# Second layers of two mixtures of experts, and one dense up product, from split 16-bit operands to f32 operands

## The chip, the cores and the metric

The kernel runs on one core of a Trainium2 chip. The metric is the device time of one execution in microseconds, of which the median over several runs is told. Lower is better.

## The reference, cut to what matters

The program takes `x` and `ctx`, both (4, 512, 256) in f32, and adds four sublayers to `x` one after the other. What matters here, in the reference's own terms (16 token blocks of 128 rows, width D = 256):

```
# sublayer 1: attention by divergence, then a dense MLP (256 -> 1024 -> 256)
h   = layernorm(f_diff, ln_g, ln_b)
mlp = gelu(h @ W1.T + b1) @ W2.T + b2
x   = x + layernorm(mlp + f_diff, ln_g, ln_b)
# sublayer 2: mixture, 8 experts, top 2, hidden 1024
mid  = relu(einsum('nd,edh->neh', t, W1) + b1)
eout = einsum('neh,ehd->ned', mid, W2) + b2
x    = x + (route * eout) @ W_out + b_out
# sublayer 3: attention with 16 heads, x = x + ctx @ Wo + bo
# sublayer 4: mixture, 8 experts, top 1, hidden 512
h = gelu(x @ W1[idx] + b1[idx]);  o = h @ W2[idx] + b2[idx];  x = x + o * score
```

## The kernel before, in words

There is one instruction stream for each engine. All of them are generated by one function, `order(p)`, which calls the same named steps in every stream. `weave(...)` takes one step of each of its generators in turn, `beside(main, (side, rate))` takes `rate` steps of a side for each step of the main one, and `pause(n)` is a step in which a stream does nothing. So the order written in `order` is the order of the instructions in each engine's queue, and waits are on semaphores in that order.

**Batches.** Sublayer 1 runs over four batches b of 512 rows. `rest(b)` normalizes `f_diff`, TensorE transposes it (L811), VectorE evicts it with gain and bias into `UZ` (L1679), and then writes it as an f16 part and an f16 remainder into `HT` (L1685, L1689). `mlp(b)` computes the up product (L870): for each of eight groups of 128 hidden columns, six f16 products of 512 columns (high by high, low by high, high by low, each over two halves of the width). ScalarE applies gelu (L1325). The down product (L881) is already in f32: 8 products of 256 columns for each of four row blocks. The dense up weights are loaded into a staging buffer and split by ScalarE (high part, L1363) and VectorE (low part, L1745): this is `split("a")`.

**Mixtures.** `route` computes which rows go to which tile of 128 rows. Mixture 0 has 39 tiles, mixture 1 has 23. Per tile, GpSimd gathers 128 rows that are already split in f16 (L2252); TensorE transposes them (L1030) and VectorE copies them out (L1937). The up product (L1048) takes, for each group of 128 hidden columns, six f16 products of 128 columns. Mixture 0 has eight such groups per tile (hc_n = 8), mixture 1 has four. ScalarE evicts with relu or gelu into f32 (L1413). VectorE makes the f16 part `mh` (L1945) and the remainder `ml` (L1947). The down product takes, per hidden group, `mh` against high and low weights side by side (L1068, 512 columns) and `ml` against the high weights (L1069, 256 columns). VectorE evicts with two instructions (L1959, L1962), in mixture 1 a third for score and residual (L1968), and GpSimd stores (L2260, L2263). The up product of tile j is woven with the down product of tile j - 1 (mixture 0) or j - 2 (mixture 1), hidden group by hidden group; the last group of a down product has no up product beside it.

**Weights.** The first-layer weights of a mixture are split in chunks of 1024 columns (`split("m")` 16 chunks, `split("n")` 8), and so are the second-layer weights (`split("p")` 16 chunks, `split("o")` 8). Each chunk is loaded by the SP queue into a staging buffer, ScalarE writes the high part (L1363) and VectorE the low part (L1745). The chunks of "m" stand beside batches 2 and 3 of sublayer 1, those of "p" beside the last batch's routing and the first tile, those of "n" and "o" beside the last batch of attention, its tail and its gate.

**Fillers.** `fill` (L805) issues products with the identity whose results are never used; their number is fixed in the code and they stand in TensorE's queue ahead of a wait.

Of the kernel before, what the change touches and what calls it, by code (L numbers as in the profile page):

```python
# [36 lines left out]
P_ORDER = 4, 5, 3, 0, 1, 2, 6, 7, 8, 9, 10, 11, 12, 13, 14, 15  # L37
P_SLOTS = "p0", "p1", "p2", "p3", "p4", "p5", "p6", "w1", "w3", "w4", "p7", "w2", "w5"
P_AT = {i: k for k, i in enumerate(P_ORDER)}
BANK = {i: i for i in range(8)} | {"p0": 0, "p2": 2}  # L40
# [34 lines left out]
class Ring:  # L75
# [3 lines left out]
    def __init__(self, aps, sem, ids, base, total):  # L79
        self.banks = [(aps[i], sem(f"mm_{BANK[i]}"), sem(f"ev_{BANK[i]}")) for i in ids]  # L80
        self.base, self.total, self.at = base, total, 0
# [68 lines left out]
def build(nc, a, out):  # L150
    ctx = ExitStack()
    with ctx:
# [32 lines left out]
        W1x = [WA(f"W1x_{i}", 128, 2 * H0, dt=F16) for i in range(2)]  # L185
# [32 lines left out]
        stage = [MZ.at, MZ.at + 4 * K, MZ.at + 8 * K]  # L218
        Q = [MZ(f"Q{i}", 128, 4, D) for i in (1, 2)]
        HT = [MZ("HT0", 128, 2, 2, S, dt=F16)]  # L220
        XB = MZ("XB", 128, 4, D)
        Q.insert(0, MZ("Q0", 128, 4, D))
        HT.append(MZ("HT1", 128, 2, 2, S, dt=F16))
        gt_at = MZ.at
        G32 = [MZ(f"G32_{i}", 128, S) for i in range(8)]
        MZ.at += 8 * K
# [5 lines left out]
        SR0 = [gz(f"SR0_{i}", 128, CH) for i in range(3)]  # L232

        SR = [FZ(f"SR{i}", 128, CH) for i in range(3)]
        SRS = [nc.alloc_sbuf_tensor_at(f"SRs{i}", [128, CH], F32, offset=o) for i, o in enumerate(stage)]
        lgz, top, idxu = FZ("lgz", 128, NT, E), FZ("top", 128, NT, 8), FZ("idxu", 128, NT, 8)
        lnm = [stats(FZ, f"m{i}", 4) for i in range(2)]
# [7 lines left out]
        SRW = [nc.alloc_sbuf_tensor_at(f"SRW{i}", [128, CH], F32, offset=WA.start + 4 * i * K) for i in range(3)]  # L245
        SRD = [nc.alloc_sbuf_tensor_at(f"SRD{i}", [128, CH], F32, offset=MZ.start + (64 + 4 * i) * K) for i in range(6, 12)]
        SRD.append(nc.alloc_sbuf_tensor_at("SRD12", [128, CH], F32, offset=FZ.start + 12 * K))
        assert FZ.start + 16 * K <= nc.sbuf_usable_end

        class Experts:  # L250


            def __init__(self, L, starts, hc, n, func, b1, b2, te, rings, rows=None):
                self.L, self.hc, self.n, self.func, self.b1, self.b2, self.te = L, hc, n, func, b1, b2, te
                n1, n2 = E * 128, E * D

                def blocks(name, n, os):
                    return [nc.alloc_sbuf_tensor_at(f"{name}{L}_{i}", [128, n], F16, offset=o) for i, o in enumerate(os)]

                self.w1h, self.w1l, self.w2 = (  # L260
                    blocks(name, n, [o + 2 * n * i for o in os for i in range(k)])
                    for name, n, os, k in zip(("w1h", "w1l", "w2_"), (n1, n1, 2 * n2), starts, (hc, hc, hc // 2)))
                w2 = [t[:, :].rearrange("p (e x n) -> p e x n", x=2, n=D) for t in self.w2]
                self.w2h, self.w2l = ([t[:, :, i, :] for t in w2] for i in range(2))
                k = hc // 4 * 2 + 1
# [4 lines left out]
                self.m32 = [rings(f"m32_{L}_{i}", 128, 4, TOK) for i in range(2)]  # L270
                self.mh = [rings(f"mh{L}_{i}", 128, 4, TOK, dt=F16) for i in range(k)]
                self.ml = [rings(f"ml{L}_{i}", 128, 4, TOK, dt=F16) for i in range(k)]
# [17 lines left out]
        E0 = Experts(0, [[MZ.start + (o + d) * K for d in (0, s)] for o, s in ((0, 32), (16, 32), (64, 32))], 8, N0, ACT.Relu, b1m, b2m0, tei0, Split2(  # L290
# [19 lines left out]
        R0 = Routing(0, 2, N0, FZ, XZ, tei0, gi0, di0)  # L310


        GB = [nc.alloc_sbuf_tensor_at(f"GB{b}", [128, 4, 2, D], F32, offset=MZ.start + (32 + 8 * b if b < 2 else 96 + 8 * b) * K) for b in range(NB)]
# [7 lines left out]
        KS = [AT(f"KS{i}", 128, 8, S, dt=F32R) for i in range(2)]  # L321
        VA = [AT(f"VA{i}", 128, 4, NH, 32) for i in range(2)]
# [11 lines left out]
        last_zone = AT.at  # L334
# [18 lines left out]
        HZ1 = Zone(nc, MZ.start + 16 * K, 16 * K)  # L353
        HL1 = HZ1("HL1", 128, 4, 2 * D, dt=F16)
        R1 = Routing(1, 1, N1, HZ1, HZ1, tei1, gi1, di1)
        VA_off = MZ.start + 80 * K
        SR1 = [nc.alloc_sbuf_tensor_at(f"SR1_{i}", [128, CH], F32, offset=VA_off + 4 * K * i) for i in range(2)]
        SR1 += [nc.alloc_sbuf_tensor_at(f"SR1_{i + 2}", [128, CH], F32, offset=last_zone + 4 * K * i) for i in range(4)]
        SR2 = [nc.alloc_sbuf_tensor_at(f"SR2_{i}", [128, CH], F32, offset=VA_off + 4 * K * i) for i in range(4)]
# [4 lines left out]
        E1 = Experts(1, [[o, o + 8 * K] for o in (MZ.start + 32 * K, MZ.start + 48 * K)] + [[MZ.start + 64 * K, last_zone]], 4, N1, ACT.Gelu, b1m1, b2m1, tei1, EZ1,  # L364
# [11 lines left out]
        for name, ids, total in (  # L376
# [4 lines left out]
            ring_of[name] = ids, [uses.get(BANK[i], 0) for i in ids], total  # L381
            for k, i in enumerate(ids):
                uses[BANK[i]] = uses.get(BANK[i], 0) + (total + len(ids) - 1 - k) // len(ids)
# [4 lines left out]
        def cut(hi, lo, src):  # L388
            return [(src[:, c:c + CH], hi[:, c:c + CH], lo[:, c:c + CH]) for c in range(0, hi.shape[1], CH)]
# [29 lines left out]
        def turn(n, k):  # L419
            return [i % k for i in range(n)]  # L420
# [1971 lines left out]
```

## Time and profile before

| what | value |
|---|---|
| median of 3 runs | 1068.06 us (1064.2 to 1073.52) |
| profiled execution, whole | 1065.64 us |
| its span in the trace | 1062.8 us |
| mean granted TensorE clock | 0.921 |
| TensorE products busy | 936.0 us (88%) |
| VectorE busy | 724.8 us (68%) |
| ScalarE busy | 459.8 us (43%) |
| GpSimd busy | 223.5 us (21%) |
| HBM traffic | 92 GB/s over the span |

The whole time of the profiled execution is 2.8 us more than its span. Stages in the trace: sublayer 1 up to about 297 us, routing to about 333 us, mixture 0 to about 560 us, its combination and the attention to about 943 us, last gate and routing to about 979 us, mixture 1 to about 1050 us.

A matmul's record contains its latency; what a product costs in a stream is the distance from one start to the next. In a busy stretch it is read as the length of a merged piece of the chain divided by its count.

### The profile page before, as it was taken

The numbers are of one execution on the slowest core, as the hardware profiler recorded it, in microseconds if no ns is written. First come the engines' busy times: TensorE is split into PE (matmuls) and PEld (weight loads), VectorE is DVE, ScalarE is ACT, GpSimd is POOL, SyncE is SP. The second block draws the span as 40 slices with busy tenths as digits, with TensorE's granted clock in tenths as the row PEclk, the third lists the DMA queues.
The fourth block names the chain that finished last, engine by engine and source line by source line (L and its number), as shares of the span: only waits on it lengthen the run. The fifth ranks groups of instructions, "written<-read, shape, count | busy, mean of one in ns | idle before, by whom it ended". The sixth has DMA issues, their size and how long they took to land.

```text
span 1062.8 us, 19958 instructions
## 1 busy us (share of the span) xinstructions
PE 936.0 (88%) x6592; PEld 578.1 (54%) x6592; DVE 724.8 (68%) x1959; ACT 459.8 (43%) x1022; POOL 223.5 (21%) x198
## 2 busy tenths in 40 slices
PE   5989998997987999999998767888999887886995
PEld 3646667574753887888874523233434333333774
DVE  6473869678688666666654386687677847464896
ACT  4354544333234534343432312346666657631432
POOL 0313311101103334443311001100010011103473
PEclk9989999998988999999999985679999989686998
DMA  9541020026184111111118574523073017333341
GB/s 293 199 165 73 1 80 0 21 60 178 52 265 140 47 52 46 52 52 49 49 32 219 104 180 62 100 32 72 2 129 72 2 44 196 120 119 105 90 124 34
DMA packets 70239, 98.63 MB, mean 93 GB/s; under 512 B 8796, under 2 KB 57183, under 8 KB 67712
## 3 DMA queue, kind: packets, MB, share of 16 engines
q1 hardware_dynamic: 60000, 61.67, 21.5%
q0 software_dynamic: 10144, 35.69, 12.3%
q8 instruction: 60, 0.98, 0.4%
q14 instruction: 35, 0.29, 0.1%
HBM read 71.04 MB, written 27.15 MB: 92 GB/s over the span
## 4 chain that ended last, share of the span: by engine, by line
PE 62%; DVE 21%; DMA 6%; ACT 6%; issue 3%; SPq 0%; POOL 0%; POOLq 0%; ACTq 0%; DVEq 0%
PE pb L1048 13%; PE pb L1068 8%; DVE MX L2050 5%; PE pb L1069 4%; PE pb L1160 4%; PE pb L881 4%; PE pb L870 3%; PE pb L805 3%; PE pb L847 3%; PE pb L834 3%; DMA QS<-qd 3%; PE pb L1184 3%; PE pb L811 2%; PE pb L890 2%; PE pb L1138 2%
## 5 line engine op out<-in xcount | busy, mean ns | idle before, releaser
L2050 DVE TENSOR_REDUCE MX<-pb 128x1 f32<-128x512 f32 x256 | 158.5, 683 | 39.8 <-PE pb L1138 39.5
L1475 ACT ACTIVATE EX<-pb 128x512 f32<-128x512 f32 x256 | 137.0, 599 | 111.9 <-PE pb L1184 111.2
L1413 ACT ACTIVATE m<-pb,b1m 128x128 f32<-128x128 f32 x404 | 115.2, 368 | 160.2 <-PE pb L1048 158.0
L1048 PE MATMUL pb<-xt,w1h 128*128 128x128 f16 x1616 | 155.9, 221 | 3.3 <-DVE xt L1937 2.3
L1068 PE MATMUL pb<-w,mh 128*128 x404 | 149.6, 380 | 4.1 <-DVE ml L1947 3.9
L1048 PEld LDWEIGHTS pb<-xt,w1h 128*128 x1616 | 120.2, 99 | 40.3 <-issue 4.8
L1048 PE MATMUL pb<-xt,w1l 128*128 128x128 f16 x808 | 112.3, 220 | 0.0
L805 PE MATMUL pb<-identh 128*128 128x512 f16 x373 | 99.1, 421 | 12.7 <-DVE identh L1584 7.2
L1069 PE MATMUL pb<-w,ml 128*128 x404 | 110.3, 273 | 0.0
L1138 PE MATMUL pb<-KS,QS 48*128 48x512 f32 x256 | 70.0, 529 | 20.8 <-DVE MX L2050 10.5
L1184 PE MATMUL pb<-QS,KS 49*128 49x512 f32 x256 | 76.6, 504 | 7.9 <-ACT EX L1475 6.1
L1160 PE MATMUL pb<-EX,VA 128*32 128x512 f32 x512 | 81.3, 699 | 1.1 <-ACT OS L1274 1.0
L805 PEld LDWEIGHTS pb<-identh 128*128 128x128 f16 x373 | 37.9, 105 | 63.2 <-issue 18.8
L1947 DVE TENSOR_TENSOR ml<-m,mh 128x512 f16<-128x512 f32 x101 | 69.9, 692 | 3.5
L1945 DVE CAST mh<-m 128x512 f16<-128x512 f32 x101 | 49.5, 490 | 32.1 <-ACT m L1413 32.0
L2252 POOL DMA_INDIRECT xr<-rows,gi x62 | 62.8, 1012 | 38.5 <-DVE gi L1905 17.7
L1138 PEld LDWEIGHTS pb<-KS,QS 48*128 48x128 f32 x256 | 28.8, 209 | 70.1 <-issue 41.2
L2260 POOL DMA_INDIRECT outs<-ob,di x39 | 38.5, 987 | 131.2 <-DVE ob L1962 131.2
L1184 PEld LDWEIGHTS pb<-QS,KS 49*128 49x128 f32 x256 | 32.7, 208 | 58.2 <-issue 38.1
L1048 PEld LDWEIGHTS pb<-xt,w1l 128*128 x808 | 63.3, 99 | 0.2
L881 PE MATMUL pb<-W2f,G 128*128 128x256 f32 x256 | 57.2, 380 | 2.1 <-DVE Q L1703 2.1
L1937 DVE COPY xt<-pb 128x512 f16<-128x512 f16 x62 | 26.2, 423 | 46.2 <-PE pb L1030 46.2
(320 smaller groups left out, 1515.5 us busy)
## 6 DMA issues: line engine op xcount, KB each, us to landing
SR<-in_w1m SPq DMA_DIRECT2D x20, 512.0 KB, 5.5
SR<-in_w2m SPq DMA_DIRECT2D x12, 512.0 KB, 4.9
KS<-kd SPq DMA_DIRECT2D x48, 128.0 KB, 5.6
QS<-qd POOLq DMA_DIRECT2D x18, 256.0 KB, 10.0
kd<-KHL POOLq DMA_DIRECT2D x8, 512.0 KB, 5.4
vd<-VAB POOLq DMA_DIRECT2D x4, 1024.0 KB, 4.3
rows<-HL POOLq DMA_DIRECT2D x8, 512.0 KB, 3.9
GB<-outs SPq DMA_DIRECT2D x8, 512.0 KB, 7.5
```

The source lines that it names most:

```text
L805: pe.matmul(r.ahead().ap[:, 0:S], identh[:, :], identh[:, :].unsqueeze(1).to_broadcast([128, 4, 128]), start=True, stop=True)
L881: ins = pe.matmul(k.ap[:, 0:D], G32[hc][:, t * 128:(t + 1) * 128], W2f[:, hc, :], start=hc == 0, stop=hc == 7)
L1048: ins = pe.matmul(k.ap[:, h4 * TOK:(h4 + 1) * TOK], wt[:, bass.ds(regs[j], 128)], M.xt[j % 2][:, xc, :], start=i == 0, stop=i == 5)
L1068: pe.matmul(k.ap, h, M.w2[hc][:, bass.ds(regs[j] * 4, 2 * D)], start=hc == 0, stop=False)
L1069: ins = pe.matmul(k.ap[:, 0:D], l, M.w2[hc][:, bass.ds(regs[j] * 4, D)], start=False, stop=hc == hc_n - 1)
L1138: pe.matmul(k.ap, QS[b % 3][64 * j:64 * j + 48, s, t * 128:(t + 1) * 128], KS[b % 2][64 * j:64 * j + 48, s, :], start=True, stop=True).the ...
L1160: ins = pe.matmul(box["o"].ap[32 * i:32 * i + 32, :], VA[b % 2][:, kc, 4 * g + i, :], EX[(m + i // 2) % len(EX)][:, i % 2, :], start=kc == ...
L1184: pe.matmul(k.ap, KS[b % 2][64 * j:64 * j + 49, s, kc * 128:(kc + 1) * 128], QS[b % 3][64 * j:64 * j + 49, s, :], start=True, stop=True).t ...
L1413: ins = act.activation(M.m32[x % 2][:, h4, :], k.ap[:, h4 * TOK:(h4 + 1) * TOK], M.func, bias=M.b1[:, bass.ds(reg + 4 * g + h4, 1)], scale ...
L1475: act.activation(EX[m % len(EX)][:, i, :], k.ap, ACT.Exp, scale=0.25).then_inc(k.out, 1)
L1947: v.tensor_tensor(l[:, :, :], m[:, :, :], h[:, :, :], ALU.subtract).then_inc(*c.up(f"mid{L}"))
L2050: v.tensor_reduce(mx[:, t, 2 * s + j:2 * s + j + 1], k.ap, AX.X, ALU.max).then_inc(k.out, 1)
```

## The change: what it does

The down products of both mixtures and the dense up product take f32 operands. In a down product, each hidden group is one f32 product of 256 columns in place of one f16 product of 512 and one of 256. In the dense up product, each group of 128 hidden columns is two f32 products of 512 columns in place of six f16 products of 512.

`HT` is f32 and VectorE writes it in the transposes' eviction, in one instruction per half, without the f16 parts. `mid` is a ring of four f32 buffers that TensorE reads directly. VectorE's instructions L1945 and L1947 are gone; the eviction of a down product is one addition of the bias.

The splits "a", "p" and "o" are gone. The dense up weights are loaded in one transfer (`W1f`), the second-layer weights of a mixture in eight transfers, one per expert, straight to their place. For mixture 0 these are issued by the step `weights`, behind all chunks of the first layer: expert 0 after the first three batches are done, experts 1 to 4 after the fourth, 5 and 6 after the last chunk is split, the bias, and expert 7 after `d01`, which is the last value that the routing writes. For mixture 1 `last_weights` issues them behind `attend_done`. The first down product of a mixture waits until all eight are there. The chunks that are left use rings of five staging buffers (mixture 0) and four (mixture 1). All chunks of mixture 0 that are left after the dense MLP of the last batch now stand ahead of the last batch's routing (`weave(sp)`), where only one of them stood before.

```diff
             for b in range(NB):
-                if b == 2:
-                    next(sp1)
...
-            sp1 = chain(sp1, p["split"]("p"))
             m3 = p["mlp"](NB - 1)
             beside(islice(m3, 8), (pres, 1.0), drain=False)
-            beside(m3, (pres, 2.0), (sp1, 2.0), drain=False)
-            beside(last, (pres, 1.0), (islice(sp1, 21), 1.14), drain=False)
+            beside(m3, (pres, 2.0), (sp, 2.0), drain=False)
+            weave(sp)
+            p["weights"]()
+            beside(last, (pres, 1.0), drain=False)
             p["route"](R0)
-            weave(islice(sp1, 6))
-            ex = p["experts"](E0)
-            next(ex)
-            weave(islice(sp1, 6))
-            weave(islice(ex, 1))
-            weave(sp1)
-            weave(ex)
+            weave(p["experts"](E0))
...
-                              chain(p["split"]("n"), islice(down, 1), pause(6), islice(down, 4), pause(4), islice(down, 4)) if last else nothing()), 1.0 if b else 1.3),
+                              p["split"](1) if last else nothing()), 1.0 if b else 1.3),
...
             p["attend_done"]()
+            p["last_weights"]()
...
+            def weights():
+                w.wait_ge(sem("x1"), NB - 1)
+                down_weights(E0, [0])
+                w.wait_ge(sem("x1"), NB)
+                down_weights(E0, [1, 2, 3, 4])
+                w.wait_ge(*split_done("w_lo", 0, len(splits[0]) - 1))
+                down_weights(E0, [5, 6])
+                load("b2", b2m0[:, :], a["L0_ffn_b2"].rearrange("e d -> (e d)").partition_broadcast(128))
+                w.wait_ge(sem("d01"), 1)
+                down_weights(E0, [7])
...
# TensorE, dense up product
-                    seq = [(W1x[x], i, c) for x, i in ((0, 0), (1, 0), (0, 1)) for c in range(2)]
-                    for n, (wt, i, c) in enumerate(seq):
-                        off = c * H0 + hc * 128
-                        ins = pe.matmul(k.ap, wt[:, off:off + 128], HT[b % 2][:, i, c, :], start=n == 0, stop=n == 5)
+                    for c in range(2):
+                        w.wait_ge(*ht[b][c].ev)
+                        ins = pe.matmul(k.ap, W1f[:, c, hc * 128:(hc + 1) * 128], HT[b % 2][:, c, :], start=c == 0, stop=c == 1)
...
# TensorE, down product of a tile
-                        w.wait_ge(sem(f"mid{L}"), x + 1)
-                        h, l = M.mh[x % len(M.mh)][:, hc % 4, :], M.ml[x % len(M.ml)][:, hc % 4, :]
-                        pe.matmul(k.ap, h, M.w2[hc][:, bass.ds(regs[j] * 4, 2 * D)], start=hc == 0, stop=False)
-                        ins = pe.matmul(k.ap[:, 0:D], l, M.w2[hc][:, bass.ds(regs[j] * 4, D)], start=False, stop=hc == hc_n - 1)
+                        w.wait_ge(*mids[x].ev)
+                        ins = pe.matmul(k.ap[:, 0:D], M.mid[x % len(M.mid)][:, hc % 4, :], M.w2[hc][:, bass.ds(regs[j] * (2 * hc_n), D)],
+                                        start=hc == 0, stop=hc == hc_n - 1)
...
# ScalarE, eviction of the up product
-                        w.wait_ge(sem(f"mid{L}"), max(x - 1, 0))
+                        if x >= len(M.mid):
+                            w.wait_ge(*downs[(x - len(M.mid)) // (hc_n // 4)].mm)
...
# VectorE, eviction of the dense transposes
-                    v.tensor_scalar(z[:, :, cc * 128:(cc + 1) * 128], k.ap.rearrange("p (t n) -> p t n", t=4), pp[:, cc:cc + 1], pp[:, 2 + cc:3 + cc],
-                                    ALU.mult, ALU.add).then_inc(k.out, 1)
...
+                    v.tensor_scalar(HT[b % 2][:, cc, :], k.ap, pp[:, cc:cc + 1], pp[:, 2 + cc:3 + cc], ALU.mult, ALU.add).then_inc(k.out, 1)
...
# VectorE, tiles of a mixture
-                def up(j, gs):
...
-                        v.tensor_copy(h[:, :, :], m[:, :, :]).then_inc(*c.up("v"))
-                        w.wait_ge(*c.last)
-                        v.tensor_tensor(l[:, :, :], m[:, :, :], h[:, :, :], ALU.subtract).then_inc(*c.up(f"mid{L}"))
...
-                    v.scalar_tensor_tensor(out=M.ob[j % 3][:, :], in0=k.ap[:, 0:D], scalar=1.0 / WS, in1=M.b2[:, bass.ds(reg, D)],
-                                           op0=ALU.mult, op1=ALU.add).then_inc(*c.up("v"))
-                    w.wait_ge(*c.last)
-                    v.scalar_tensor_tensor(out=M.ob[j % 3][:, :], in0=k.ap[:, D:2 * D], scalar=1.0 / WS, in1=M.ob[j % 3][:, :],
-                                                 op0=ALU.mult, op1=ALU.add).then_inc(k.out, 1)
+                    v.tensor_tensor(M.ob[j % 3][:, :], k.ap[:, 0:D], M.b2[:, bass.ds(reg, D)], ALU.add).then_inc(k.out, 1)
```

## Rows read from the trace of the kernel before

**Rows 1.** Page, part 1: busy us of each engine, share, instructions
```profile
PE 936.0 (88%) x6592; PEld 578.1 (54%) x6592; DVE 724.8 (68%) x1959; ACT 459.8 (43%) x1022; POOL 223.5 (21%) x198
```

**Rows 2.** Stretches: us, busy PE, PEld, DVE, ACT, POOL, clock, DMA share, GB/s
```profile
50.00:105.00 55.00, 50.13 (x200) 33.54 (x199) 30.45 (x97) 24.96 (x53) 13.72 (x11) 0.94 0.30 115
...
300.00:345.00 45.00, 34.34 (x198) 21.40 (x197) 39.88 (x103) 19.62 (x27) 10.22 (x8) 0.77 0.70 225
...
375.00:550.00 175.00, 174.29 (x2150) 141.07 (x2148) 112.95 (x224) 72.14 (x254) 65.87 (x63) 1.00 0.16 48
```

**Rows 3.** Timeline inside mixture 0, TensorE: start us, length us, what
```profile
420.34 0.38 PE L1068 MATMUL pb<-w,mh 128*128 x1
...
420.55 0.27 PE L1069 MATMUL pb<-w,ml 128*128 x1
...
420.66 0.39 PE L1048 MATMUL pb<-xt,w1h 128*128 128x128 f16 x4
...
421.00 0.38 PE L1068 MATMUL pb<-w,mh 128*128 x1
```

**Rows 4.** Page, part 5: costliest groups, busy us, mean ns, idle before
```profile
L1413 ACT ACTIVATE m<-pb,b1m 128x128 f32<-128x128 f32 x404 | 115.2, 368 | 160.2 <-PE pb L1048 158.0
...
L1947 DVE TENSOR_TENSOR ml<-m,mh 128x512 f16<-128x512 f32 x101 | 69.9, 692 | 3.5
L1945 DVE CAST mh<-m 128x512 f16<-128x512 f32 x101 | 49.5, 490 | 32.1 <-ACT m L1413 32.0
```

**Rows 5.** Timeline inside mixture 1, VectorE: the same instruction of two following tiles
```profile
1009.95 0.42 DVE L1959 SCALAR_TENSOR_TENSOR ob<-pb,b2m 128x256 f32<-128x256 f32 x1
...
1012.81 0.42 DVE L1959 SCALAR_TENSOR_TENSOR ob<-pb,b2m 128x256 f32<-128x256 f32 x1
```

**Rows 6.** Page, part 5: the dense down product, in f32
```profile
L881 PE MATMUL pb<-W2f,G 128*128 128x256 f32 x256 | 57.2, 380 | 2.1 <-DVE Q L1703 2.1
```

**Rows 7.** Chain of waits in sublayer 1, start us, length us, what
```profile
87.50 1.72 PE pb L834 x4
...
204.91 5.18 PE pb L870 x24
...
217.88 13.83 PE pb L881 x64
...
268.80 1.68 PE pb L934 x16
```

**Rows 8.** Timeline, weight loads and products where f16 gives way to f32
```profile
281.11 0.17 PEld L985 LDWEIGHTS pb<-M,oh 128*128 128x128 f16 x4
```

**Rows 9.** Timeline, TensorE at the same place
```profile
281.24 0.17 PE L986 MATMUL pb<-Mc,oh 128*128 128x8 f16 x1
281.26 0.46 PE L881 MATMUL pb<-W2f,G 128*128 128x256 f32 x1
```

**Rows 10.** Chain of waits, batches 0 and 1, VectorE's splits
```profile
60.50 1.13 DVE W1x L1745
...
67.11 0.77 DVE HT L1685 x2
...
157.49 4.13 DVE HT L1685 x2
161.64 3.32 DVE HT L1689 x2
```

**Rows 11.** Chain of waits, from the last batch to the first down product
```profile
296.72 1.14 DVE w1l L1745
...
315.69 1.22 DVE w L1745
...
329.02 0.19 DVE d L1919
...
341.40 2.88 PE pb L805 x8
```

**Rows 12.** Chain of waits, behind the attention's end
```profile
947.49 1.22 DVE w L1745
```

More of the change, by code:

```diff
@@ L231, in build @@
         VAB = gz("VAB", 128, 4, NH, 32)
[L232 to L237, printed above, removed]
+        SR = [FZ(f"SR{i}", 128, CH) for i in range(5)]
         XZ = Zone(nc, SZ.start, 16 * K)
@@ L254, in __init__ @@
                 self.L, self.hc, self.n, self.func, self.b1, self.b2, self.te = L, hc, n, func, b1, b2, te
[L255 to L265, printed above, removed]
+                self.step = hc * D
+                self.w1h, self.w1l = ([nc.alloc_sbuf_tensor_at(f"{name}{L}_{i}", [128, E * 128], F16, offset=os[i // hc] + 256 * E * (i % hc))
+                                       for i in range(2 * hc)] for name, os in (("w1h", starts[0]), ("w1l", starts[1])))
+                w2 = nc.alloc_sbuf_tensor_at(f"w2_{L}", [128, E * self.step], F32, offset=starts[2])
+                self.w2 = [w2[:, i * D:i * D + (E - 1) * self.step + D] for i in range(hc)]
+                self.w2e = [w2[:, e * self.step:(e + 1) * self.step] for e in range(E)]
                 width, dt = ((2 * D, F16), (2 * D + 2, F32))[L]
@@ L463, in nop, with skip_split @@
             return iter(())
-        def skip_split(tag):
-            yield from pause(1 + 2 * len(splits[tag][0]))
+        def skip_split(L):
+            yield from pause(1 + 2 * len(splits[L]))
         def order(p):
@@ L542, in order @@
             p["attend_done"]()
+            p["last_weights"]()
             weave(islice(tails[NB - 1], 8))
-            beside(chain(tails[NB - 1], gates([NB - 1])), (down, 0.3), drain=False)
+            weave(chain(tails[NB - 1], gates([NB - 1])))
             p["route"](R1)
-            ex = p["experts"](E1)
-            next(ex)
-            weave(down)
-            weave(ex)
+            weave(p["experts"](E1))
             p["finish"]()
@@ L647, in split, with down_weights, last_weights @@
                     yield
-                    if i + ahead < len(chunks):
-                        fetch(i + ahead)
+                    if i + n < len(chunks):
+                        fetch(i + n)
                     yield
-            def experts(M):
-                yield
-                if M.L == 0:
-                    yield
-                    b2 = a["L0_ffn_b2"].rearrange("e d -> (e d)")
-                    for half, i in ((1, 2), (0, 13)):
-                        w.wait_ge(*lo_token("p", i))
-                        load("b2", b2m0[:, half * CH:half * CH + CH], b2[half * CH:half * CH + CH].partition_broadcast(128))
+            def down_weights(M, es):
+                for e in es:
+                    load(f"w2{M.L}", M.w2e[e], a[f"w2m{M.L}"][:, e * M.step:(e + 1) * M.step])
+            def weights():
[8 more added lines that the diff above has]
+                down_weights(E0, [7])
+            def last_weights():
+                down_weights(E1, [0, 1])
+                w.wait_ge(bO.banks[0][2], bO.base[0] + 4 * (NB - 1))
+                down_weights(E1, [2, 3])
+                w.wait_ge(*split_done("w_lo", 1, len(splits[1]) - 1))
+                down_weights(E1, [4, 5, 6, 7])
             def combine(b):
@@ L1312, in rest @@
                 yield from pause(2 + RP)
-                T.skip(2)
+                ht[:] = T.take(), T.take()
                 yield
@@ L1735, in kv, with split @@
                     yield
-            def split(tag):
-                chunks, bufs, turns = splits[tag]
+            def split(L):
+                chunks, bufs = splits[L], staged[L]
                 yield
```

274 lines of the change are left out of this document (90 added, 184 removed).

## Prediction

> **What bounds the kernel now.** I read the page's busy times first: TensorE 936 us of the span, VectorE 725 us [rows 1]. A share of the span says nothing of a single stage, so I read the table by stretches next. From 375 to 550 us, inside mixture 0, TensorE's products fill 174.3 of 175 us at the full clock (2.4 GHz), VectorE 113, ScalarE 72 [rows 2]. That stage is TensorE's alone: VectorE's splits of the hidden values cost 119.4 us over the kernel [rows 4], and none of it is on the path. From 300 to 345 us TensorE has only 34 of 45 us and a mean clock of 0.77, while VectorE has 40 [rows 2]: there VectorE leads. In sublayer 1 the chain alternates between the two.
>
> Then I read the timeline inside mixture 0 for the cost of one hidden group. From one L1068 to the next is 0.66 us: 0.21 for the 512-column product, 0.11 for the 256-column one, and 0.34 for six up products, so 0.056 us each [rows 3]. Eight groups and four transposes of 0.056 make 5.5 us per tile. In mixture 1 the same VectorE instruction of two tiles stands 2.86 us apart [rows 5]; four groups of 0.66 and the transposes' 0.22 give 2.86, so TensorE bounds this one too.
>
> **What an f32 product costs.** The dense down product is already in f32 with 256 columns. It has 4 batches x 4 row blocks x 8 groups = 128 products and 256 records [rows 6]: two records a product. A run of 64 records takes 13.83 us, 0.216 each [rows 7], so 0.432 us a product. It replaces 0.216 + 0.109 = 0.325. That is **+0.107 us per hidden group**.
>
> For 512 columns, four records in 1.72 us are two products of 0.86 [rows 7]; 24 f16 products of 512 columns take 5.18 us, 0.216 each [rows 7]. A dense up group goes from 6 x 0.216 = 1.30 to 2 x 0.86 = 1.72: **+0.424 us**.
>
> **The weight load in front of it.** Products of 8 columns are short enough to show the load: f16 loads follow each other at 25 ns (four in 0.17 us, the last of them 0.096 long) [rows 8], f32 records at 1.68 / 16 = 0.105 us [rows 7]. An f32 load cannot hide behind a 0.056 us up product. The trace has one such change: an f16 product starts at 281.24, the f32 record behind it at 281.26 and is 0.46 long instead of 0.38 [rows 9 and 6], so it stood 0.08 us for its weights behind a product that gave 0.025 of cover: 0.11 in all. Behind an up product the cover is 0.056, so I take 0.110 - 0.056 = **0.054 us** at each change from f16 to f32. Its bounds are 0 (the load is drawn further ahead) and 0.08 (as measured). The second record's load and the next f16 load lie under 0.216 us records.
>
> The order in the queue is up group, down group in turn; the last down group follows another down group. So a tile of mixture 0 has 7 such changes, one of mixture 1 has 3.
>
> **The sum, part by part.**
> - *Mixture 0.* A woven tile: 8 x 0.107 + 7 x 0.054 = 1.234 us. 38 of them and a last one of 8 x 0.107: **+47.7**.
> - *Mixture 1.* 4 x 0.107 + 3 x 0.054 = 0.59; 21 woven tiles and two of 0.43: **+13.2**.
> - *Dense up.* 32 groups x 0.424 = +13.6, all in stretches where TensorE leads. VectorE loses from its path the two "a" chunks (the one at 60.50 and a like one, 2.3 us) and batch 0's conversion (2.1 us, from 67.11), but TensorE sits idle only 4.9 of 55 us there [rows 10, 2]: -4.0. In batch 1 the conversion is 4.13 + 3.32 = 7.45 us of the chain [rows 10], yet TensorE waits behind it only 2.1 us [rows 6]: -2.1. In batches 2 and 3 it lies under the 64 f32 records [rows 7]: nothing. **+7.5**.
> - *Into mixture 0.* Three more chunks (12 of 16 were done, as one stood at 296.72) now stand ahead of the last batch's statistics, 3 x 1.22 = +3.7; the data are there, since their loads wait only for chunks five earlier. Gone from the path are the chunk at 315.69 (-1.1) and those around the first two tiles (chunks of 1.22 us between the first gather and the second tile's up product, which I take to hold the path less than twice: -2.0) [rows 11]. **+0.6**, with bounds -3 and +6.
> - *Into mixture 1.* Two chunks, at 947.49 and one like it, lie between the attention's last products and the gate's statistics: -2.4 [rows 12]. Four more stand on ScalarE and VectorE in the last batch of attention; at most 4 us of them are on the chain, I take 1.6. **-4.0**, with bounds -7 and 0.
> - *The ends.* Each mixture's last tile loses one eviction of 0.42 us [rows 5]: **-0.9**.
>
> Costed at nothing: 119.4 us of VectorE's splits, under TensorE [rows 4]. ScalarE's new wait, for the down product two tiles back: it ended a tile's time before, and ScalarE has 72 of 175 us [rows 2]; queued behind it are only the next evictions. SP's queue gives eight transfers in place of sixteen chunks, of the same bytes. Behind its wait on `d01` stand only the loads of the combination, 220 us later; those of mixture 1 stand ahead of the last gate's rows, behind a wait that is met long before. GpSimd's queue is not touched.
>
> Sum: 47.7 + 13.2 + 7.5 + 0.6 - 4.0 - 0.9 = +64.1. The profiled execution took 1065.6 us, so **1130 us**. It lies 2.4 us below the median of 1068.06; I leave the forecast at 1130.
>
> **Rivals.**
> 1. *The weight load hides.* If the first f32 load is drawn ahead of more than one product, the 38 x 7 + 21 x 3 = 329 changes cost nothing: -17.8, 1112 us. Against it: the 0.46 us record [rows 9]. For it: that is a single place, at the end of a run of tiny products. The Trainium skill, "TensorE: Matmul & The Clock Gate", section "The mechanism", says that the array has a 64-deep reorder window and pulls a weight load to the background buffer ahead of products in flight. By that rule the loads would hide; the trace agrees only for one product ahead. Chance 0.17.
> 2. *Mixture 0 waits for its weights.* The first down product now needs all eight experts. Expert 7 is issued at `d01`, 329.2 us [rows 11]. Six experts and the bias are 7.3 MB; from 297 us on at the stretch's 225 GB/s [rows 2] they last until about 330, expert 7 until 335. The filler ends at 344.3 [rows 11]. So 9 us are in hand. At two thirds of that rate the last weights come at 353, 9 us late, and the half clock behind the idle time adds some 3: 1142 us. Chance 0.07.
> 3. *Shorter tiles*, on the other side: the saved VectorE time shows, and the kernel gets faster. Its place is the down product, and it needs an f32 product that costs one record, 0.216 us: -0.109 x 404, -14 for the dense part, +17.8 for changes, and the small terms, 1015 us. The point where it turns is 0.27 us a product. The 256 records of 128 products [rows 6] say 0.43. Chance 0.02.
> 4. *The transitions give more*: both at their good bounds, another -7, and the dense up product half hidden, another -4: 1119 us. Chance 0.12.
>
> The forecast itself has 0.62. **Range 1110 to 1142**: down to rival 1 with its own spread, up to rival 2, which also holds a change that costs 0.08 us (329 x 0.026 = +8.6) with the transitions' bad bounds in part. What differs by less than 1% (about 11 us) can't be told from no change. Faster by over 1%: 0.02; within it: 0.01; slower: 0.97.
>
> **What would show each step.** In mixture 0 the tiles are 6.7 us apart (6.35 if the load hides), in mixture 1 3.45. The down product's line has 808 records, 0.216 apart, and one in two (but for the last group of a tile) is 0.05 longer. A dense up group takes 1.72 us. VectorE is busy at least the splits' 119 us less. Weight splits are gone between 329 and 340 us, and nothing waits for the weights' transfers. The prediction is wrong if the tiles stay at 5.5 us, if one product leaves one record, or if the first down product waits for a transfer.

## The result

The changed kernel takes **1121.46 us** (median of 10 runs, 1110.16 to 1125.57), the kernel before 1067.05 us in 10 runs beside it (1061.7 to 1077.28). The ratio is **1.048**, with a 95% interval of 1.0428 to 1.0531. The execution profiled took 1123.13 us, against a forecast of 1130 made for the execution before of 1065.64. Ratios are formed from runs in the chip's faster state alone, which leaves out four of the twelve runs of experiment 3 (1073.41 to 1076.76 us).

The page of the changed kernel, parts 1 and 5 (busy time, share of the span, instructions; then groups by line with busy time, mean ns of one, and idle time ahead of them):

```profile
PE 1002.6 (89%) x6528; PEld 645.4 (58%) x6528; DVE 539.4 (48%) x1653; ACT 434.7 (39%) x996; POOL 218.3 (19%) x198
...
L995 PE MATMUL pb<-w,mid 128*128 x808 | 246.4, 402 | 0.1
L1337 ACT ACTIVATE mid<-pb,b1m 128x128 f32<-128x128 f32 x404 | 115.5, 369 | 234.1 <-PE pb L979 234.1
...
L1859 DVE TENSOR_TENSOR ob<-pb,b2m 128x256 f32<-128x256 f32 x62 | 26.3, 425 | 281.3 <-PE pb L995 281.3
...
L995 PEld LDWEIGHTS pb<-w,mid 128*128 128x128 f32 x808 | 127.9, 191 | 4.3 <-issue 0.3
...
L802 PE MATMUL pb<-HT,W1f 128*128 128x512 f32 x128 | 58.7, 608 | 0.0
```

VectorE lost 185 us of busy time and TensorE gained 67 (against [rows 1]). The mixtures have 39 x 8 + 23 x 4 = 404 down products, which leave 808 records (L995): two a product, as in the dense layer [rows 6]. Ahead of them TensorE's idle time is 0.1 us in all.

The stretches of the changed kernel (start:end us; length; busy time and instructions of PE, PEld, DVE, ACT, POOL; granted clock; DMA share; GB/s) answer to [rows 2]:

```profile
50.00:105.00 55.00, 51.35 (x198) 34.62 (x197) 28.65 (x108) 26.44 (x62) 13.74 (x11) 0.97 0.31 115
300.00:352.00 52.00, 38.18 (x230) 24.28 (x228) 28.72 (x109) 5.91 (x13) 8.73 (x8) 0.84 0.54 209
355.00:600.00 245.00, 245.00 (x2467) 206.63 (x2467) 27.81 (x75) 84.27 (x292) 77.22 (x73) 1.00 0.13 39
1031.00:1110.00 79.00, 78.86 (x814) 68.44 (x815) 26.32 (x63) 27.47 (x93) 37.72 (x38) 0.98 0.32 93
```

In mixture 0 (355:600) TensorE has 245.00 of 245 us, while VectorE falls from nearly two thirds of the time to 11%. The stage was TensorE's before, and the relief of VectorE buys next to nothing there (under 3 us, taken apart below).

**Where the time went.** I took the same instructions as marks in both traces (start of the last four writes of `X` in sublayer 1, first down product of mixture 0, first multiplication of the combination on ScalarE, last output copy of the third attention batch, first up product of mixture 1, end) and compared the distances, in us. The forecast's 47.7 and 13.2 for the mixtures stand here less one eviction of 0.42 us each, its term for the ends:

| stage | before | after | difference | forecast |
|---|---|---|---|---|
| to the last `X` of sublayer 1 | 295.1 | 302.5 | +7.4 | +7.5 |
| from there to the first down product | 49.0 | 49.1 | +0.1 | +0.6 |
| mixture 0, up to the combination's first multiplication | 223.4 | 267.7 | +44.3 | +47.3 |
| combination and attention, three batches | 291.1 | 300.7 | +9.6 | 0 |
| last batch, gate, into mixture 1 | 120.6 | 110.9 | -9.7 | -4.0 |
| mixture 1 and the end | 83.5 | 90.4 | +6.9 | +12.8 |

The fourth row is no effect of the change, as the next section shows. Without it the differences add up to +49; 4.8% of 1067 is 51.

### The profile page after: what moved, and what is told of

It is laid out like the page before. It is cut to its first block, busy times and chain, and to the rows that moved or that the text cites. A ratio compares the mean times of both kernels' runs of the same rounds, so it can differ in the third digit from the quotient of the medians.

```text
span 1121.3 us, 19352 instructions
## 1 busy us (share of the span) xinstructions
PE 1002.6 (89%) x6528; PEld 645.4 (58%) x6528; DVE 539.4 (48%) x1653; ACT 434.7 (39%) x996; POOL 218.3 (19%) x198
## 4 chain that ended last, share of the span: by engine, by line
PE 68%; DVE 18%; ACT 5%; DMA 4%; issue 3%; POOL 0%; SPq 0%; POOLq 0%; ACTq 0%; DVEq 0%
PE pb L995 17%; PE pb L979 12%; PE pb L812 5%; PE pb L802 5%; DVE MX L1935 4%; PE pb L1088 4%; PE pb L747 3%; PE pb L1112 3%; PE pb L770 3%; PE pb L783 3%; PE pb L1066 2%; PE pb L821 2%; PE pb L1036 1%; DMA QS<-qd 1%; ACT EX L1397 1%
## 5 line engine op out<-in xcount | busy, mean ns | idle before, releaser
L995 PE MATMUL pb<-w,mid 128*128 x808 | 246.4, 402 | 0.1
L1337 ACT ACTIVATE mid<-pb,b1m 128x128 f32<-128x128 f32 x404 | 115.5, 369 | 234.1 <-PE pb L979 234.1
L1859 DVE TENSOR_TENSOR ob<-pb,b2m 128x256 f32<-128x256 f32 x62 | 26.3, 425 | 281.3 <-PE pb L995 281.3
L995 PEld LDWEIGHTS pb<-w,mid 128*128 128x128 f32 x808 | 127.9, 191 | 4.3 <-issue 0.3
L741 PE MATMUL pb<-identh 128*128 128x512 f16 x373 | 89.9, 392 | 10.9 <-DVE identh L1507 7.1
L1088 PE MATMUL pb<-EX,VA 128*32 128x512 f32 x512 | 83.7, 726 | 1.1 <-ACT OS L1204 1.0
L741 PEld LDWEIGHTS pb<-identh 128*128 128x128 f16 x373 | 35.9, 100 | 57.6 <-issue 12.0
L2137 POOL DMA_INDIRECT xr<-rows,gi x62 | 60.2, 970 | 35.1 <-issue 17.9
L802 PE MATMUL pb<-HT,W1f 128*128 128x512 f32 x128 | 58.7, 608 | 0.0
L812 PEld LDWEIGHTS pb<-W2f,G 128*128 128x128 f32 x256 | 48.4, 190 | 7.9 <-issue 1.4
```

The lines of the kernel that those rows point to most:

```text
L741: pe.matmul(r.ahead().ap[:, 0:S], identh[:, :], identh[:, :].unsqueeze(1).to_broadcast([128, 4, 128]), start=True, stop=True)
L802: ins = pe.matmul(k.ap, W1f[:, c, hc * 128:(hc + 1) * 128], HT[b % 2][:, c, :], start=c == 0, stop=c == 1)
L812: ins = pe.matmul(k.ap[:, 0:D], G32[hc][:, t * 128:(t + 1) * 128], W2f[:, hc, :], start=hc == 0, stop=hc == 7)
L995: ins = pe.matmul(k.ap[:, 0:D], M.mid[x % len(M.mid)][:, hc % 4, :], M.w2[hc][:, bass.ds(regs[j] * (2 * hc_n), D)], start=hc == 0, stop=hc ...
L1088: ins = pe.matmul(box["o"].ap[32 * i:32 * i + 32, :], VA[b % 2][:, kc, 4 * g + i, :], EX[(m + i // 2) % len(EX)][:, i % 2, :], start=kc == ...
L1337: ins = act.activation(M.mid[x % len(M.mid)][:, h4, :], k.ap[:, h4 * TOK:(h4 + 1) * TOK], M.func, bias=M.b1[:, bass.ds(reg + 4 * g + h4, 1 ...
```

## Experiments

**1. Both kernels once more.** The combination and three batches of attention took 9.6 us more in the changed kernel, although the diff touches nothing there: either the memory's layout moved, or executions differ. No edit in either run.

> The kernel before, unaltered, for a second profile. In the two profiles so far, the stretch from the combination's first multiply to the end of attention batch 2 took 291.1 us before and 300.6 us after, with no instruction changed in it. Theory A (it is spread between executions): this profile differs from 291.1 by some us. Theory B (the moved KS and VA buffers cost it): it is 291 within 1 us again. The other stages repeat within 1 us: 215 us of mixture 0 from its first down product, 37.5 us from the last output copy of attention to the first up product of mixture 1, 83.6 us from there to the end.

> The changed kernel, unaltered, for a second profile. Theory A (spread): the stretch from the combination's first multiply to the end of attention batch 2 differs from 300.6 us by some us. Theory B (layout): 300.6 within 1 us. The tiles of mixture 0 are 6.75 us apart and of mixture 1 3.46 us, as in the first profile, in either.

Measured: 1058.31 us for the kernel before, 1107.52 us for the changed one. The stretch was 288.3 us in the first and 288.1 us in the second, where the first pair of traces has 291.1 and 300.7. The same program spreads over 12.5 us there, so the +9.6 is chance between executions; most of it comes in steps (the third batch takes 59.3 or 63.5 us, the first one 76, 79 or 83 us). All other distances stayed within 3 us of the first pair.

The granted clock goes with these steps. The third batch, from the last output copy of the second batch to its own, in the kernel before and in the changed one (columns as in [rows 2]):

```profile
799.20:858.60 59.40, 52.38 (x307) 20.46 (x307) 50.12 (x112) 37.05 (x72) 0.00 (x0) 0.96 0.15 33
```

```profile
856.40:920.00 63.60, 57.28 (x307) 21.89 (x307) 50.04 (x112) 37.07 (x72) 0.00 (x0) 0.88 0.15 31
```

Each engine has the same number of instructions; the clock is 0.96 in one and 0.88 in the other. In the eleven traces of this document the whole stretch takes 288.1 us at a mean clock of 0.91 at one end and 300.6 us at 0.86 at the other. Why one execution is granted less clock there than another is open. It shows in whole runs too: the two runs of the changed kernel at 1110 us have 0.947, those from 1121 us up 0.929 to 0.934.

The first row of the table is less certain than it looks. The four traces of kernels with the sublayer as before reach the mark at 293.3 to 295.1 us, the six with the changed kernel's sublayer at 299.8 to 306.3, so its +7.4 could have come out between +5 and +13.

**2. The dense up product alone**, taken from the kernel before:

```diff
-                    seq = [(W1x[x], i, c) for x, i in ((0, 0), (1, 0), (0, 1)) for c in range(2)]
-                    for n, (wt, i, c) in enumerate(seq):
...
+                    for c in range(2):
+                        w.wait_ge(*ht[b][c].ev)
+                        ins = pe.matmul(k.ap, W1f[:, c, hc * 128:(hc + 1) * 128], HT[b % 2][:, c, :], start=c == 0, stop=c == 1)
...
-            sp0 = p["split"]("a")
```

> The kernel before with only the dense up product in f32: W1 loaded in one transfer, no split of it, HT written in f32 by the transposes' eviction (behind it one tiny memset gives the signal that the old conversion gave). Both mixtures as before. Theory (the forecast's term): +13.6 us of products, -4.0 and -2.1 of VectorE's path: +7.5 us, 1074.5 us, ratio 1.007; the last batch's x is written at 302.5 us in place of 295.1. Rival (VectorE led sublayer 1, the products are hidden): 1067 us, 295 us.

Measured: 1080.38 us (6 runs, 1071.92 to 1084.32), ratio **1.0103** (1.0052 to 1.0153), +11 us with an interval of 6 to 16, which holds the +7.5 expected. The last four writes of `X` begin at 302.3 us, 7.2 later than before and beside the full change's 302.5. So the whole term of the sublayer is this product's. The dense up product (L864) in the chain of waits (start us, length us, what):

```profile
95.09 1.72 PE pb L864 x4
...
100.29 6.87 PE pb L864 x16
```

Four records of 512 columns are one group of two f32 products and take 1.72 us, as the other f32 product in [rows 7] had given; the next four groups take 6.87, 1.72 each.

**3. Mixture 1's down product alone**, from the kernel before: f32 operands, weights in eight transfers, split "o" gone; mixture 0 and the dense layer as before:

```diff
+                        if L:
+                            w.wait_ge(*mids[x].ev)
+                            ins = pe.matmul(k.ap[:, 0:D], M.mid[x % 4][:, hc % 4, :], M.w2f[hc // 2][:, bass.ds(regs[j] * 4 + hc % 2 * D, D)],
+                                            start=hc == 0, stop=hc == hc_n - 1)
...
-                              chain(p["split"]("n"), islice(down, 1), pause(6), islice(down, 4), pause(4), islice(down, 4)) if last else nothing()), 1.0 if b else 1.3),
+                              p["split"]("n") if last else nothing()), 1.0 if b else 1.3),
```

> The kernel before with only mixture 1's second layer in f32: its weights straight to their place in eight transfers behind the attention's end, no split of them, down product in f32, one eviction. Theory A (the chunks of the second layer beside the last attention batch and the gate were on the path for some 10 us, as the two profiles say: 37.5 us against 33.4 us behind the last output copy, and 5.6 us less in the two quarters before): -9.7 us there, +6.75 us in the mixture: -3 us, 1064 us, ratio 0.997. Theory B (as forecast, -4.0 us there): +2.8 us, 1070 us, ratio 1.003. Rival C (products as forecast, +12.8 us, the profile of before was unlucky): 1070 to 1076 us.

Measured: 1070.74 us (12 runs) beside 1072.33 us of before (17 runs), ratio **0.9936** (0.9895 to 0.9978). That ratio leaves out four of the twelve runs, and they are its longer ones; the means of all runs (1069.0 and 1072.6 us) give 0.997, with an interval of 0.992 to 1.001 by my own estimate. So the times alone show no sure gain, but they do rule out the loss of +8.8 us (0.8%) that my own terms for this part add up to (+12.8 - 4.0). The stages are clearer. The last batch of attention with the gate takes 111.0 us here (before 120.6), mixture 1 takes 90.4 (before 83.5): -9.6 + 6.9 = -2.7 us. The two stages together take 201.4 us here and 201.2 to 201.4 in the two traces of the changed kernel, against 203.6 to 204.5 in the three traces that have the old mixture 1: a gain of 2 to 3 us. The other distances are those of before within the spread of experiment 1.

**4. The down product in one block behind which the up products stand**, in both mixtures of the changed kernel. This leaves one change from f16 to f32 in a tile, not seven or three:

```diff
-                    weave(ups, downs)
+                    weave(downs)
+                    weave(ups)
```

> The changed kernel, with TensorE's order in a tile altered: one up group, then all groups of the down product, then the other up groups, in place of up and down in turn. Theory (the f32 weight load is not covered by a 0.056 us product, 0.056 us at each change from f16 to f32): changes per tile fall from 7 to 1 in mixture 0 and from 3 to 1 in mixture 1, so 38 x 6 x 0.056 + 21 x 2 x 0.056 = -15.1 us: 1106 us, tiles 6.41 us and 3.34 us apart. Rival (the longer records are an artefact, or the loss stands at any mixture of the two types): tiles stay at 6.75 us and 3.46 us, 1121 us.

Measured: 1119.37 us (4 runs), ratio 1.0483 (1.0423 to 1.0543): no gain, and mixture 0 takes 267.6 us. A miss. The timeline shows why (start us, length us, engine, line, op, out<-in, count, idle before):

```profile
430.92 0.39 PE L979 MATMUL pb<-xt,w1h 128*128 128x128 f16 x4
431.14 0.28 PE L979 MATMUL pb<-xt,w1l 128*128 128x128 f16 x2
431.57 0.69 PE L995 MATMUL pb<-w,mid 128*128 x2 [0.15 <-issue]
```

The last up product starts near 431.2 and the block at 431.57, some 0.37 us later, with no other engine to wait for. TensorE's sequencer had begun the load of tile j + 2's expert register 0.35 us before (430.85) and was 0.458 us in it. In the woven order two f32 records of 0.216 us stand just ahead of this tile's first short products, and no gap shows; in the block order all that stands there is short, which is my reading of why the load comes through. The gap took nearly all of the six changes' 0.34 us. The waits of TensorE's weight loads between 380 and 580 us (us in total, times, longest) show it in 27 tiles:

```profile
PEld pb L995 <- issue: 8.7, 27, 0.4
```

In mixture 1, where a register load stands only at every few tiles, most tiles came down from 3.46 to 3.35 us, and those at a load went up to 3.58 to 4.23.

**5. The first layer's last chunks beside the routing**, as the kernel before has them, in the changed kernel:

```diff
+            beside(last, (pres, 1.0), (sp, 1.14), drain=False)
             weave(sp)
             p["weights"]()
-            beside(last, (pres, 1.0), drain=False)
```

> The changed kernel with the last five chunks of mixture 0's first layer given back to their old place: beside the last batch's normalization and routing, in VectorE's idle stretches there, not ahead of it; the weights' transfers behind them as before. Theory (in the changed kernel five chunks of 1.14 us stand on VectorE's path from 304.15 to 309.83 us): 3 to 5 us less up to the first up product, 1117.5 us. Rival (the chunks come to stand at other places of the same path): within 1 us of the changed kernel.

Measured: 1117.2 us (4 runs), ratio 1.0408 (1.0359 to 1.0457), against 1.048 (1.0428 to 1.0531): 7 parts in a thousand less, but the intervals overlap. From the last `X` to the first down product it is 44.7 us instead of 49.1, and 44.5 and 43.6 in experiments 6 and 7, which hold this edit too. The changed kernel's chain of waits shows what went:

```profile
302.48 1.67 DVE X L1624 x4
304.15 5.68 DVE w1l L1654 x5
309.83 1.32 DVE stm L1480 x4
```

Five chunks stood between `X` and its statistics. In this run one chunk is there:

```profile
308.01 1.14 DVE w1l L1654
309.15 1.32 DVE stm L1480 x4
```

The profiled execution gained little in all: its `X` was written 3.8 us later than the changed kernel's, since its first dense up product already came 3.7 us later, ahead of any instruction that the edit moves.

**6. Both edits.**

> Both of the last edits together: the down product of a tile in one block, and the five chunks beside the routing. If the two are independent: -15.1 - 4 = -19 us against the changed kernel, 1102 us, ratio 1.033 to the kernel before. Rival (the block's gain depends on ScalarE's evictions, which the first tiles lack): less than the sum by 2 us or more.

Measured: 1109.88 us (4 runs), ratio 1.0359 (1.0317 to 1.04). A miss as well: 1102 was expected. The interval overlaps that of experiment 5, and mixture 0 still takes 267.8 us. Of the 7.4 us between the profiled executions of experiments 5 and 6, 3.6 lie ahead of the last `X` and 3.0 in the combination and attention, where the two kernels are the same. The block adds nothing that can be measured.

**7. Experiment 6 with the register load behind the block**, where 16 f32 records of 0.216 us stand ahead of it:

```diff
-                    if L == 0 and j + 2 < M.n:
-                        regs[j + 2] = entry(mybir.EngineType.PE, M.te[0], j + 2, (E - 1) * 128)
                     weave(downs)
+                    if L == 0 and j + 2 < M.n:
+                        regs[j + 2] = entry(mybir.EngineType.PE, M.te[0], j + 2, (E - 1) * 128)
-                    weave(ups)
                     if L == 1 and j < M.n and j % REGS == REGS - 1:
                         regs.update(entries(mybir.EngineType.PE, M.te[0], j + 1, min(REGS, M.n - j - 1), (E - 1) * 128))
+                    weave(ups)
```

> As block_and_beside, but TensorE's register load for a later tile's expert (and in mixture 1 the one for six tiles) stands behind the down block, not ahead of it. In down_in_one_block the tiles of mixture 1 came 0.11 us closer, as 2 changes of 0.056 us say, but those of mixture 0 stayed at 6.77 us: between the last up product before the block (431.20) and the first of the block (431.57) stand 0.37 us, in which the sequencer ends a register load of 0.46 us that began at 430.85. Theory (the gap is that load, no longer run off under other work): tiles of mixture 0 at 6.41 us, of mixture 1 at 3.34 us without the longer ones (4.24, 3.57, 3.91) at the reloads, 13 to 15 us less than block_and_beside: 1096 us, ratio 1.023. Rival (f32 weight loads cost the same in one block, or ScalarE's evictions come too late): tiles stay at 6.77 us, 1110 us.

Measured: 1100.53 us (4 runs, 1096.88 to 1104.69), ratio **1.024** (1.0194 to 1.0286), below experiment 6's and clear of it by an interval. VectorE's evictions of the down product show the tiles of mixture 0:

```profile
423.43 0.42 DVE L1860 TENSOR_TENSOR ob<-pb,b2m 128x256 f32<-128x256 f32 x1 [3.52 <-PE pb L995]
429.84 0.42 DVE L1860 TENSOR_TENSOR ob<-pb,b2m 128x256 f32<-128x256 f32 x1 [3.52 <-PE pb L995]
436.25 0.42 DVE L1860 TENSOR_TENSOR ob<-pb,b2m 128x256 f32<-128x256 f32 x1 [3.52 <-PE pb L995]
```

6.41 us a tile, 0.34 less than the changed kernel's 6.75. That is six changes of 0.056. Mixture 0 took 255.9 us instead of 267.7. Only the place of the register loads differs from experiment 6, whose tiles take 6.77 us as those of experiment 4 do: the register load was the reason of the miss.

**8. Mixture 1 alone, with this order** (experiment 3, down product in one block, register loads behind it).

> As mixture1_only (0.9936 of the time before), with mixture 1's down products in one block per tile and the register loads behind it. Theory: 21 x 2 x 0.056 = 2.4 us less than mixture1_only, tiles 3.34 us apart: ratio 0.991 to 0.992, so faster than both kernels. Rival (the order costs elsewhere, as ScalarE's evictions wait for ring buffers): 3.46 us tiles or longer ones at the reloads, ratio 0.993 to 0.995.

Measured: 1067.61 us (12 runs) beside 1073.62 (17 runs), ratio **0.9964** (0.9931 to 0.9996). The stage did shrink: tiles of 3.35 us, 89.0 us to the end instead of 90.4. That is 1.4 us where 2.4 were expected. The ratio doesn't show it: it lies above both what I had expected and the rival, and its interval overlaps that of experiment 3. 1.4 us is less than 12 runs of this kernel can tell. Its interval ends just below 1; which of the two versions is better is open.

## Why the prediction was right, and where its terms were not

**The price of an f32 product** (+0.107 us a group) and **the price of the change from f16 to f32** (+0.054) held. Mixture 0's tiles of the changed kernel (VectorE's evictions; then TensorE inside a tile):

```profile
425.16 0.42 DVE L1859 TENSOR_TENSOR ob<-pb,b2m 128x256 f32<-128x256 f32 x1 [5.99 <-PE pb L995]
431.90 0.42 DVE L1859 TENSOR_TENSOR ob<-pb,b2m 128x256 f32<-128x256 f32 x1 [5.99 <-PE pb L995]
```

```profile
426.57 0.65 PE L995 MATMUL pb<-w,mid 128*128 x2
427.06 0.39 PE L979 MATMUL pb<-xt,w1h 128*128 128x128 f16 x4
427.29 0.28 PE L979 MATMUL pb<-xt,w1l 128*128 128x128 f16 x2
427.40 0.43 PE L995 MATMUL pb<-w,mid 128*128 x1
```

Tiles stand 6.74 to 6.75 us apart (5.50 + 1.234 = 6.73 by the forecast; two places have 7.10 and 6.39, which average the same). A hidden group is 427.40 - 426.57 = 0.83 us: two records of 0.216, six up products of 0.056, and 0.06 left over. The record at 427.40 is 0.43 us long where one behind an f32 record is 0.38, and its successor comes 0.27 us behind instead of 0.216. TensorE's weight load for it began at 427.34, with the last up product and not before:

```profile
427.34 0.30 PEld L995 LDWEIGHTS pb<-w,mid 128*128 128x128 f32 x2
```

**Rival 1** (the load hides, tiles of 6.35 us) fell at this line, and experiment 7 confirms the size of the term: fewer changes, less time, at 0.056 each. The rule of the Trainium skill behind it, a pull-ahead of weight loads past products in flight ("TensorE: Matmul & The Clock Gate", section "The mechanism"), is borne out here for one product only. The same page, section "Weight-path perf modes — Fast Weight Load (FWL) and DoubleRow", says that the fast load is off for FP32 inputs. The traces fit it, with 0.025 us a load in f16 [rows 8] and 0.105 in f32 [rows 7], though no run here shows that this is the reason.

**Mixture 0, +47.3 forecast, +44.3 measured.** Two things of the kernel before were not in the sum. Its tiles were not all 5.50 us: at four places, six tiles apart, two following tiles took some 5.81 and 5.57 us, with smaller excesses beside them 1.7 us in all, while the changed kernel has none of it. The timeline of before at one of them:

```profile
368.90 2.36 POOL L2284 TENSOR_TENSOR X<-X,bc 128x1024 f32<-128x1024 f32 x1
...
369.44 2.12 DVE L1945 CAST mh<-m 128x512 f16<-128x512 f32 x1 [0.78 <-ACT m L1413]
...
372.54 0.39 PE L1068 MATMUL pb<-w,mh 128*128 x1 [0.22 <-DVE ml L1947]
```

While GpSimd adds to `X`, VectorE's cast takes 2.12 us instead of 0.42, `ml` is late, and TensorE waits 0.22 us. And the first tile took 6.1 us from its first down product to its eviction in both kernels, where +1.2 was forecast. TensorE's start of its first two down groups, before:

```profile
344.07 0.63 PE L1068 MATMUL pb<-w,mh 128*128 x1
...
345.30 0.38 PE L1068 MATMUL pb<-w,mh 128*128 x1
```

The first group took 1.23 us instead of 0.66 (mean granted clock 0.68 from 340 to 345 us), and the eviction stood behind a copy of transposes in VectorE's queue, 1.00 us after the last product's start where the changed kernel has 0.51: 0.6 and 0.5 us that a steady tile doesn't have. 47.3 - 1.7 - 1.2 = 44.4. In the second execution of the kernel before, the first group took 0.66 us and the eviction came 1.5 us behind, after a weight split, both splits of hidden values and two copies; the sum was 6.1 again.

**Mixture 1, +12.8 forecast, +6.9 measured: the term that was most off.** The step that failed is "TensorE bounds this one too", read from two neighbouring tiles [rows 5]. Those tiles were right: 2.86 us before and 3.46 after (3.45 forecast). The stage was not made of such tiles alone. The waits of TensorE in mixture 1 before (waiting line <- releaser: us in total, times, longest), and the row of the page of before that had already said for both mixtures what the forecast put at nothing (3.9 us of idle time ended by `ml`):

```profile
PE pb L1068 <- DVE ml L1947: 2.1, 3, 1.1
PE pb L1030 <- issue: 1.3, 3, 0.5
PE pb L1048 <- issue: 0.5, 1, 0.5
```

```profile
L1068 PE MATMUL pb<-w,mh 128*128 x404 | 149.6, 380 | 4.1 <-DVE ml L1947 3.9
```

and of the changed kernel:

```profile
PE pb L979 <- issue: 0.5, 1, 0.5
```

Six tiles before took 3.24 to 3.63 us, 3.15 us too much in all, where TensorE reloads the expert registers and then finds `ml` late. After the change there are none, and of the waits one is left; my reading is that the longer queued work of 3.46 us a tile covers the reload. The last four distances, with VectorE's splits and three evictions a tile in the chain, came to 9.32 us before, and to 10.14 us now: +0.8 where +2.0 was forecast. The first tile came 1.2 us sooner, where +0.6 was forecast; its two splits and the second eviction, which are gone, would account for that. 12.8 - 3.15 - 1.2 - 1.8 = 6.65. In one sentence: mixture 1 stood on VectorE's splits and on the reloads at its start, at three places and at its end for some 6 us, and the forecast took the stage as TensorE's from start to end. Experiment 3, which changes this part alone, has the same 90.4 us. How much of it is the splits and how much the reloads no run separates.

**Into mixture 1, -4.0 forecast, -9.7 measured**, beyond my bound of -7. The step that failed is the assumption "at most 4 us of them are on the chain", for which no row stood. The eight executions without the split "o" take 110.8 to 113.0 us here (110.9 and 110.8 the changed kernel, 111.0 experiment 3), the three with it 120.1 to 120.6. Of it, 3.3 us went between two output copies late in the last batch, 2.3 from there to its last one, 1.5 up to the last gate's statistics and 2.6 from there to mixture 1's first up product; the first half of the batch kept its time. So the part beside the attention gave 5.6 us where 1.6 was forecast, and the part behind it 4.1 where 2.4 was. The high part of a chunk stands on ScalarE between the exponentials, here in the timeline of before:

```profile
928.28 1.09 ACT L1363 ACTIVATE w<-SR 128x1024 f16<-128x1024 f32 x1
...
932.48 1.06 ACT L1363 ACTIVATE w<-SR 128x1024 f16<-128x1024 f32 x1
```

There a chunk has two places where it can hold the path, 1.1 us on ScalarE and 1.22 on VectorE; that it held the path at both is argued, not shown. The clock moves with it. The last batch's tail before (915:955), in experiment 3 (915:952) and after (970:1012):

```profile
915.00:955.00 40.00, 34.26 (x173) 15.36 (x171) 19.68 (x75) 20.57 (x33) 2.88 (x2) 0.83 0.40 132
```

```profile
915.00:952.00 37.00, 31.86 (x187) 14.60 (x180) 16.64 (x87) 15.38 (x29) 2.89 (x2) 0.94 0.36 126
```

```profile
970.00:1012.00 42.00, 35.39 (x201) 16.05 (x199) 19.96 (x98) 17.01 (x33) 2.89 (x2) 0.93 0.40 148
```

A mean granted clock of 0.83, between the levels of 1.2 and 2.4 GHz, became 0.93 and 0.94. How much of the 9.7 us is chunks and how much is clock I can't separate; no run changed one without the other.

**Dense up, +7.5 forecast, +7.4 measured** (experiment 2: +7.2). In the stretch from 50 to 105 us TensorE is busy for 51.35 of 55 us, hardly more than before [rows 2], and each group costs 1.72 us: the product bounds the stage, and the gains on VectorE were as small as taken. That the two numbers meet within 0.1 us is luck, by the spread of 6.5 us given in experiment 1.

**Into mixture 0, +0.6 forecast, +0.1 measured**, in two halves that nearly cancel: +2.8 up to the first up product and -2.8 from there to the first down product (+2.6 and -2.0 by the forecast's terms). Experiment 5 shows that the first half is the five chunks' 5.68 us ahead of the statistics; leaving one there, as before, is worth 4.4 us. The forecast had counted three more than before, and there are four, since only eleven were done by the last `X` and not twelve.

**Rival 2** (mixture 0 waits for its weights) fell. SP's queue of the changed kernel (start us, length us, issues), the page's DMA part (issues, size, median us to landing), the same between 335 and 350 us, and the chain of waits at the first down product:

```profile
297.23 13.43 SPq L500 DMA_DIRECT2D w<-in_w2m  x7
310.70 0.43 SPq L500 DMA_DIRECT2D b2m<-in_L_ffn_b  x1
339.97 0.33 SPq L500 DMA_DIRECT2D w<-in_w2m  x1
```

```profile
w<-in_w2m SPq DMA_DIRECT2D x8, 1024.0 KB, 9.1
```

```profile
w<-in_w2m SPq DMA_DIRECT2D x1, 1024.0 KB, 4.9
```

```profile
350.02 1.73 PE pb L741 x8
351.75 0.43 PE pb L995 x2
```

Expert 7 was issued at 339.97 and landed 4.9 us later, at 344.9; the median of 9.1 comes from the seven that were issued close together. The first down product started near 351.6, behind the fillers (L741), and no wait for a transfer stands in the chain. So 6.7 us were in hand, of the 9 forecast: the issue moved back by 10.8 us (from 329.2), the first down product by 7.5. **Rival 3** (one record a product) fell at the 808 records. **Rival 4** had the right sign for the way into mixture 1, and the wrong one for the dense layer.

So the forecast of 1130 stood 6.9 us above the profiled execution, which itself had 9.6 us of the attention's spread. Against the terms alone (+49 in place of +64.1) it was 15 us too high, nearly all of it from the two terms of mixture 1 (5.9 and 5.7 us) and 3 us of mixture 0. The 9.6 us of chance in the attention made up for most of that (1.0 us more went outside the span, 2.8 before and 1.8 after), so that the forecast came within 6.9 us is in part luck; the second execution of the changed kernel, 1107.52 us, lies below the range.

## What to carry to other kernels

Count a change of number format per stage, not per kernel: where TensorE has every microsecond of a stage, as in mixture 0 and the dense layer, f32 products in place of split f16 ones cost their full price, and where the splits stand on the path, as around mixture 1, the same edit gives that back and 2 to 3 us more. Read a stage's period over all of its tiles, not from two neighbours: stalls at the reloads, beside another engine's large operation and in the tail were gains that the simpler pipeline got here without asking. Before instructions are regrouped to save weight-load changes, look at what the engine's own sequencer does in between; here a register load had eaten the whole gain until it was put behind the block.

## What the runs showed of the hardware that was not expected

- A register load on TensorE's sequencer (0.458 us) leaves no gap under woven products (0.1 us of idle time ahead of 808 records in the changed kernel) and costs 0.36 us a tile ahead of a block (experiments 4 and 7: 6.77 and 6.41 us a tile).
- A GpSimd addition of 128 x 1024 f32 (2.36 us) stretched a VectorE cast beside it from 0.42 to 2.12 us; in the changed kernel, without such a cast, the tiles beside it keep their 6.75 us.
- The combination and three batches of attention took 288 to 301 us in executions of the same program; 59.4 us for one batch at a granted clock of 0.96, or 63.6 at 0.88. Why the clock differs is open, and it sets how finely any of these kernels can be compared.
